# Keeping a quarter of the transposed adjacency rows between two graph layers, and moving four small steps of layer 2 from VectorE to ScalarE

### Which function is being tuned?

```python
def sensitivity(r, mu, sigma):                      # mu 1.0, sigma 0.5
    return jnp.exp(-(1.0 / r - 1.0 / mu) ** 2 / (2.0 * sigma * sigma))

def _L0_gnn_ref(z, dist_matrix, W, B):
    msg = z @ W + B
    weights = jnp.where(dist_matrix < 1.0, sensitivity(dist_matrix, 1.0, 0.5), 0.0)
    return weights @ msg

def _mamba(h, ...):                                 # D_INNER 256, D_STATE 16, D_CONV 4
    xz = h @ w_in
    xc, z = (xz[:, :D_INNER], xz[:, D_INNER:])
    xpad = jnp.pad(xc, ((D_CONV - 1, 0), (0, 0)))
    u = silu(sum((xpad[k:k + L] * conv_w[:, k] for k in range(D_CONV))) + conv_b)
    dbc = u @ w_xp
    dt = softplus(dbc[:, :DT_RANK] @ w_dt + b_dt)
    B, C = ...                                      # the other columns of dbc
    dA = jnp.exp(dt[:, :, None] * -jnp.exp(A_log)[None])
    dBu = dt[:, :, None] * B[:, None, :] * u[:, :, None]
    hst = dA * hst + dBu; ys = hst @ C              # a scan over rows
    return ((ys + u * D_skip) * silu(z)) @ w_out

h = relu(layernorm(x));  x = x + _L0_gnn_ref(h, adj, W, B)
h = relu(layernorm(x));  h = relu(adj @ h @ gcn_w + gcn_b)
h = layernorm(h) * ln_g + ln_b
return x + _mamba(h, ...)
```

### What was edited?

In layer 1, from group 1 on, the steps 2, 6, 10 and 14 transpose the tile before it is masked; VectorE copies the transposed tile from PSUM to a staging buffer in two halves, masks it from there into the buffer of edges, and ScalarE takes the logarithm from that buffer in one instruction. SyncE stores the staging buffer to DRAM (1 MB). These steps use a third PSUM slot for their first half. VectorE masks the plain tiles one step ahead. The layer norm of layer 1's result moves from VectorE to GpSimd. Layer 2 loads the stored tiles in those steps and multiplies from the slot, with neither transpose nor copy. In layer 2's preparation ScalarE takes four things from VectorE: applying the norm, the conv's unshifted tap with its bias, the copy of the projection out of PSUM, and 1+s of softplus (VectorE's last passes are regrouped).

```diff
+KEEP = 4
+KEPT = 2
+RAWS = K // KEEP
+
+
+def raw(g, k):
+
+    return k % KEEP == KEPT and not (isinstance(g, int) and g == 0)
+
+
+def raw_no(g, k):
+
+    return RAWS * (g - 1) + (k + KEEP - 1 - KEPT) // KEEP
+
+
+def plain_no(g, k):
+
+    if isinstance(g, int) and g == 0:
+        return k
+    return K + (K - RAWS) * (g - 1) + k - (k + KEEP - 1 - KEPT) // KEEP
...
+def pool_variance_steps(nc, stats, mean, var, diff):
+
+    return [
+        lambda: nc.gpsimd.tensor_tensor(mean, stats[:, :, 1], stats[:, :, 4], ALU.add),
+        lambda: nc.gpsimd.tensor_tensor(diff, stats[:, :, 1], stats[:, :, 4], ALU.subtract),
+        lambda: nc.gpsimd.tensor_tensor(var, stats[:, :, 2], stats[:, :, 5], ALU.add),
+        lambda: nc.gpsimd.tensor_scalar(mean, mean, 0.5, None, ALU.mult),
+        lambda: nc.gpsimd.tensor_scalar(diff, diff, 0.5, None, ALU.mult),
+        lambda: nc.gpsimd.tensor_tensor(diff, diff, diff, ALU.mult),
+        lambda: nc.gpsimd.tensor_scalar(var, var, 1.0 / D, EPS, ALU.mult, ALU.add),
+        lambda: nc.gpsimd.tensor_tensor(var, var, diff, ALU.add),
+    ]
...
+    stage = sb("stage", [P, 2, JB * GR])
...
-    turn_ps = ps[:, 0:4 * BANK].rearrange("p (s c) -> p s c", s=2)
+    turn_ps = [ps[:, 0:2 * BANK], ps[:, 2 * BANK:4 * BANK], ps[:, 6 * BANK:8 * BANK]]
...
+    def slot_of(g, k, s):
+
+        return turn_ps[2 if raw(g, k) and s == 0 else s]
...
+        def keep_raw(g, q):
+            n = RAWS * (g - 1) + q
+            sp.wait_ge(copied, 2 * n + 4)
+            sp.dma_start(rows_turned[g, q], stage[:, q % 2]).then_inc(raw_kept[q % 2], 16)
...
+                if k in (KEPT + 5, KEPT + 9, KEPT + 13):
+                    keep_raw(g, (k - KEPT - 5) // KEEP)
+                if k == KEPT + 1 and not (isinstance(g, int) and g == 1):
+                    keep_raw(g - 1, RAWS - 1)
...
+        def norm_group(g):
+            o = own * g + POOL_VARIANCE - 1 + NEWTON
+            for r in range(RB):
+                ins = nc.gpsimd.tensor_scalar(rows[:, r, :], x1[:, r, :], mean[:, r:r + 1], root[:, r:r + 1],
+                                              ALU.subtract, ALU.mult)
+            chain(ins, o + 1)
+
+            nc.gpsimd.tensor_scalar(h2[:, RB * g:RB * (g + 1), :], rows, 0.0, None, ALU.max).then_inc(h2_ready, 1)
+
+        for g in range(G):
+            variance(g)
+            newton(g)
+            norm_group(g)
+            pool.wait_ge(h2_ready, g + 1)
+            pool.sem_inc(rows_free, 1)
...
+            if raw(g, k):
+                act.wait_ge(raw_masked, raw_no(g, k) + 1)
+                e = edge[:, k % EDGES, :]
+                nc.scalar.activation(e, e, ACT.Ln, bias=TINY).then_inc(ln_done, 2)
+                return
...
             for k in range(K):
+                if raw(g, k):
+                    weigh(g, k - 2)
                 logarithm(g, k)
-                weigh(g, k - 2)
+                if not raw(g, k):
...
+        def mask_raw(g, k):
+            c, n = K * g + k, raw_no(g, k)
+            q = k // KEEP
+
+            dve.wait_ge(raw_kept[q % 2], 16 * (RAWS // 2 * (g - 1) + q // 2 + 1))
+            for s in range(2):
+                dve.wait_ge(turned, 2 * c + s + 1)
+                nc.vector.tensor_copy(stage[:, q % 2, s * 2 * BANK:(s + 1) * 2 * BANK], slot_of(g, k, s)
+                                      ).then_inc(copied, 1)
+
+            after(dve, mm_done, c - EDGES + 1)
+            dve.wait_ge(copied, 2 * n + 4)
+            a = stage[:, q % 2]
+            nc.vector.scalar_tensor_tensor(out=edge[:, k % EDGES, :], in0=a, scalar=1.0, in1=a, op0=ALU.is_lt,
+                                           op1=ALU.mult).then_inc(raw_masked, 1)
+
+        def mask_ahead(g, k):
+
+            ahead = k + 1 if k % KEEP != KEPT - 1 else k + 2
+            if ahead < K:
+                mask(g, ahead)
+            elif not (isinstance(g, int) and g == G - 1):
+                mask(g + 1, 0)
...
+                exponent(g, k - 2)
+                if k == LAG:
                     take_y(g - 1)
-                exponent(g, k - 2)
-                if k == LAG + 3:
+                if raw(g, k):
+                    mask_raw(g, k)
+                else:
+                    mask_ahead(g, k)
+                if k == LAG + 4:
                     add_x(g - 1)
-                if k == LAG + 4:
-                    variance(g - 1)
-                if k == LAG + 6:
-                    newton(g - 1)
-                if k == LAG + 7:
-                    norm_group(g - 1)
+
+        with dve.Fori(1, G - 1) as g:
+            group(g)
+        group(G - 1)
         exponent(G - 1, K - 2)
         exponent(G - 1, K - 1)
         take_y(G - 1)
         add_x(G - 1)
-        variance(G - 1)
-        newton(G - 1)
-        norm_group(G - 1)
...
-            c = K * g + k
-            pe.wait_ge(masked, c + 1)
+            c, n = K * g + k, raw_no(g, k)
+            if raw(g, k):
+                pe.wait_ge(adj_here[k % SLOTS], 16 * (K // SLOTS * g + k // SLOTS + 1))
+            else:
+                pe.wait_ge(masked, plain_no(g, k) + 1)
             for s in range(2):
 
-                after(pe, ln_done, 2 * c + s - 1)
+                if raw(g, k) and s == 0:
+                    pe.wait_ge(copied, 2 * n + 1)
+                elif s and k and raw(g, k - 1):
+                    pe.wait_ge(copied, 2 * n + 2)
+                elif s == 0 and k and raw(g, k - 1):
+                    pe.wait_ge(ln_done, 2 * (c - 2) + 1)
+                else:
+                    after(pe, ln_done, 2 * c + s - 1)
...
+    kept_rows = adj_slot[:, KEPT].rearrange("p r c -> p (r c)")
...
+                    elif raw(g, k):
+                        sp.wait_ge(mm_done, K * g + k - SLOTS + 1)
                     else:
-                        sp.wait_ge(turned, JB * (K * g + k - SLOTS + 1))
-                    sp.dma_start(adj_slot[:, k % SLOTS], adj_v[g, :, :, k * CW:(k + 1) * CW]
-                                 ).then_inc(adj_here[k % SLOTS], 16)
+                        back = 3 if isinstance(g, int) and (g == 0 or g == 1 and k < KEPT) else 2
+                        sp.wait_ge(turned, JB * (plain_no(g, k) - back))
+                    if raw(g, k):
+                        sp.dma_start(kept_rows, rows_turned[g, k // KEEP]).then_inc(adj_here[k % SLOTS], 16)
+                    else:
+                        sp.dma_start(adj_slot[:, k % SLOTS], adj_v[g, :, :, k * CW:(k + 1) * CW]
+                                     ).then_inc(adj_here[k % SLOTS], 16)
...
+            if k == 4:
+                act.wait_ge(mean_root, g)
+                for r in range(RB):
+                    ins = nc.scalar.activation(hn[:, r, :], hn[:, r, :], ACT.Identity, scale=root[:, r:r + 1],
+                                               bias=work[:, r:r + 1])
+                ins.then_inc(hn_ready, 1)
...
+                if q < H:
+                    nc.scalar.activation(conv[:, q, :], misc, ACT.Identity, scale=conv_w_sb[:, q, TAPS - 1:TAPS],
+                                         bias=conv_b_sb[:, q:q + 1])
                 dst = xc[:, q, HIST:] if q < H else zr[:, q - H, :]
                 nc.scalar.activation(dst, misc, ACT.Identity).then_inc(xz_ready, 1)
...
+                act.wait_ge(xp_ps, g)
+
+                after(act, dt_ps, H * (g - 1))
+                after(act, bc_stored, 16 * (g - 1))
+                nc.scalar.activation(xp[:, :], misc[0:BC + RANK, :], ACT.Identity).then_inc(xp_read, 1)
...
-                nc.scalar.activation(zr[:, :, :], sig[:, :, :], ACT.Ln, bias=1.0).then_inc(soft_ready, 1)
+                nc.scalar.activation(low[:, :, :], sig[:, :, :], ACT.Identity, bias=1.0).then_inc(soft_sum, 1)
+                act.wait_ge(soft_sum, g)
+                nc.scalar.activation(zr[:, :, :], low[:, :, :], ACT.Ln).then_inc(soft_ready, 1)
...
-                    if product_in(g):
-                        act.wait_ge(turned, JB * (K * g + k) + b + 1)
+                    if product_in(g) and not raw(g, k):
+                        act.wait_ge(turned, JB * plain_no(g, k) + b + 1)
...
-                for r in range(RB):
-                    ins = nc.vector.tensor_scalar(hn[:, r, :], hn[:, r, :], mean[:, r:r + 1], root[:, r:r + 1],
-                                                  ALU.subtract, ALU.mult)
-                ins.then_inc(hn_ready, 1)
+                nc.vector.scalar_tensor_tensor(out=work[:, :], in0=mean[:, :], scalar=-1.0, in1=root[:, :],
+                                               op0=ALU.mult, op1=ALU.mult).then_inc(mean_root, 1)
...
-                nc_first = nc.vector.tensor_scalar(conv[:, h, :], xc[:, h, 0:GR], conv_w_sb[:, h, 0:1],
-                                                   conv_b_sb[:, h:h + 1], ALU.mult, ALU.add)
-                chain(nc_first, o + TAPS * h + 1)
-                for t in range(1, TAPS):
+                for t in range(TAPS - 1):
...
-            if (k, last) == (11, False):
-
-                dve.wait_ge(xp_ps, g)
-
```

(147 more changed lines are left out.)

4 lines of the change are left out of this document (1 added, 3 removed).

### What does the profiler show before the change?

One profiled execution on the slowest core, in us unless ns is written; L12 is line 12 of the kernel. 1 busy time (PEld: TensorE's weight loads), 2 busy tenths in 40 slices (PEclk: granted clock), 3 DMA queues, 4 the chain that ended last, 5 costly groups with the idle time before them and its releaser, 6 DMA issues.

```text
span 3249.3 us, 42552 instructions
## 1 busy us (share of the span) xinstructions
PE 3057.6 (94%) x13504; PEld 1827.7 (56%) x13504; DVE 2776.2 (85%) x2520; ACT 2504.0 (77%) x2956; POOL 796.3 (25%) x600
## 2 busy tenths in 40 slices
PE   4999999999999999999999999999999999999865
PEld 4665555555555655555655555655556555565422
DVE  7988888888888888870169999999999999999987
ACT  5899999999999999993466666667666676666642
POOL 3400000000000000000024444444444444444444
PEclk9999999999999999999999999999999999999978
DMA  7576666666667666665576766667776777667522
GB/s 223 162 207 191 197 197 196 192 199 189 201 195 208 194 197 200 195 179 163 177 247 250 269 254 249 249 241 277 260 248 248 257 267 262 246 242 264 204 90 83
DMA packets 329551, 696.18 MB, mean 214 GB/s; under 512 B 13865, under 2 KB 48178, under 8 KB 313010
## 3 DMA queue, kind: packets, MB, share of 16 engines
q1 hardware_dynamic: 329394, 694.28, 65.2%
HBM read 684.79 MB, written 9.44 MB: 214 GB/s over the span
## 4 chain that ended last, share of the span: by engine, by line
PE 33%; issue 29%; ACT 16%; POOL 12%; DVE 8%; SPq 1%; DMA 1%; ACTq 0%; POOLq 0%; DVEq 0%
PE ps_layer L470 14%; POOL y L783 10%; ACT edge L275 7%; ACT edge L269 7%; PE ps_layer L1123 6%; PE ps_layer L458 6%; PE ps_layer L1109 4%; DVE hs L1057 3%; ACT edge L261 1%; DVE adj_slot L337 1%; PE ps_layer L1158 1%; POOL whole L794 1%; PE ps_layer L1166 1%; DMA adj_slot<-in_adj_dram 1%; SPq L182 0%
## 5 line engine op out<-in xcount | busy, mean ns | idle before, releaser
L470 PE MATMUL ps_layer<-edge,msg 128*128 128x512 f32 x2048 | 939.7, 603 | 34.7 <-DVE yt L349 33.3
L1123 PE MATMUL ps_layer<-whole,h 128*128 128x512 f32 x2048 | 968.7, 596 | 0.0
L946 ACT ACTIVATE whole<-ps_layer 128x512 f32<-128x512 f32 x1024 | 555.9, 594 | 533.9 <-PE ps_layer L1109 533.0
L343 DVE SCALAR_TENSOR_TENSOR edge<-edge 128x2048 f32<-128x2048 f32 x256 | 600.0, 2344 | 156.0 <-ACT edge L275 155.9
L783 POOL TENSOR_TENSOR y<-y,hc 128x1024 f32<-128x1024 f32 x224 | 528.2, 2358 | 780.2 <-DVE hc L1066 779.9
L1057 DVE TENSOR_TENSOR_SCAN hs<-da,state,ps_layer 128x512 f32<-128x512 f32 x512 | 626.1, 1264 | 52.6 <-ACT da L930 44.2
L1109 PEld LDWEIGHTS ps_layer<-ident,adj_slot 128*128 128x128 f32 x4096 | 480.4, 142 | 279.8 <-issue 257.9
L470 PEld LDWEIGHTS ps_layer<-edge,msg 128*128 128x128 f32 x2048 | 376.3, 194 | 420.3 <-issue 418.7
L337 DVE SCALAR_TENSOR_TENSOR adj_slot<-adj_slot 128x2048 f32<-128x2048 f32 x256 | 588.4, 2298 | 17.4 <-DMA adj_slot<-in_adj_dram 16.2
L458 PEld LDWEIGHTS ps_layer<-ident,adj_slot 128*128 128x128 f32 x4096 | 468.0, 143 | 176.0 <-issue 86.3
L1109 PE MATMUL ps_layer<-ident,adj_slot 128*128 128x128 f32 x4096 | 543.9, 277 | 11.3 <-issue 7.6
(11 more groups left out here) (93 smaller groups left out, 1369.4 us busy)
## 6 DMA issues: line engine op xcount, KB each, us to landing
adj_slot<-in_adj_dram SPq DMA_DIRECT2D x512, 1024.0 KB, 5.8
bc_sb<-bc_rows SPq DMA_DIRECT2D x128, 1024.0 KB, 6.4
x_both<-in_x_dram SPq DMA_DIRECT2D x16, 256.0 KB, 6.3
out_dram<-x_both SPq DMA_DIRECT2D x16, 256.0 KB, 6.1
og<-out_dram SPq DMA_DIRECT2D x16, 256.0 KB, 7.0
out_dram<-og SPq DMA_DIRECT2D x16, 256.0 KB, 11.9
bc_rows<-xp SPq DMA_DIRECT2D x16, 64.0 KB, 2.2
b_bc<-in_L_gnn_B_dram SPq DMA_DIRECT2D x1, 512.0 KB, 15.9
```

Of the source, the lines that this page charges most:

```text
L343: nc.vector.scalar_tensor_tensor(out=e, in0=e, scalar=2.0, in1=e, op0=ALU.subtract, op1=ALU.mult).then_inc(expo_done, 1)
L470: ins = nc.tensor.matmul(acc, msg[:, j, :], edge[:, k % EDGES, b * GR:(b + 1) * GR], start=(j == 0), stop=(j == N // P - 1))
L946: nc.scalar.activation(whole[:, k % 2, b, :], bank(b % 2), ACT.Identity).then_inc(kept, 1)
L1123: ins = nc.tensor.matmul(acc, h2[:, j, :], whole[:, k % 2, b, :], start=first, stop=last)
```

### How fast was the old version?

| what | value |
|---|---|
| time, median of 3 (range) | 3258.68 us (3256.77 to 3268.3) |
| profiled execution, its own time / its span | 3251.05 us / 3249.3 us |
| busy: TensorE, VectorE, ScalarE, GpSimd | 3057.6, 2776.2, 2504.0, 796.3 us |
| loads of adj | 512 of 1024 KB, 5.8 us from issue to landing |
| moved over the span | 696.18 MB, 214 GB/s |
| mean granted TensorE clock | 0.976 of full speed |

### What happened to the run time?

The kernel now needs 2.5% more time.

The changed kernel takes 3342.96 us (median of four runs, 3339.52 to 3348.36) beside 3261.1 us of the kernel before: ratio 1.025, 95% interval 1.0224 to 1.0276. It is slower by 82 us.

The account below looks back on a forecast made before the run. The prediction took ScalarE as busiest in layer 1 and VectorE, in place of TensorE, as layer 2's new limit. 3259 us, less 100 in layer 2, plus 3 in layer 1, gave near 3160 us, range 3105 to 3220.

Parts of the forecast that it names:

- Layer 1, said to cost 3 us at the likeliest: Layer 1 as a whole: a change of -5 to +25 us, likeliest near +3, with ScalarE's work hardly changed.
- the term of the norm's move from VectorE to GpSimd: Layer 1: the norm's exit frees some 3 us a group on VectorE, against 9.8 us a group for wider PSUM copies.
- The strongest way to the other side: Layer 1: a kept step stalls ScalarE by 2 us, over 60 steps 120 us, giving 3280 us; chance of slower 0.06.
- That VectorE had room for them: Layer 1: VectorE idled 10 us a group waiting for ScalarE, so the extra 6.5 us fits, with thin slack in kept steps.
- Layer 2, said to gain 100 us: Layer 2: fourteen groups give 88 us, the first group with preparation 8, the two last together 4: 100 us.
- what is left of VectorE's waits: Layer 2: about 3 us of waits a group beside VectorE's 92 us of work, so a group takes 95 us.
- The forecast's 6 us in fourteen groups: Layer 2: a group of about 101 us takes 6 us less, booked as 88 us over fourteen groups.

### Why was the prediction wrong?

The forecast was 3160 us, 100 us faster; the kernel became 82 us slower. The main cause is one wait of ScalarE in layer 1: once a group it stands about 6.7 us for GpSimd's variance, 100.7 us in 15 groups. With the root (the logarithm and exponential of the norm's variance) taken two steps later by ScalarE and nothing else changed, that wait was gone and the kernel took 3202.93 us instead of 3342.96, 1.8% faster than the kernel before (ratio 0.982, 0.9791 to 0.985).

**Layer 1, said to cost 3 us at the likeliest, cost 141.** The step that failed is the term of the norm's move from VectorE to GpSimd. It was booked as a gain of some 3 us a group for VectorE, and the other side of the move was not priced: eight dependent steps on GpSimd, between VectorE's statistics and a root at a fixed place in ScalarE's order, on the engine that was busy for 1132 of 1140 us. The page before had no row for those steps on GpSimd; VectorE's own took 0.16 to 0.17 us each, and GpSimd needs 0.19 to 0.23 us for one, 2.25 us for all eight, when VectorE is quiet. Among VectorE's passes of 2.28 us, four of the eight took 2.1 to 2.3 us in each of the 15 groups, so the chain lasted about 10 us, and ScalarE's work at hand covered only 3.4 of them. The change had also put the sum that starts the chain one step later (with the root left where it was), which ate slack that could have hidden some of it.

That GpSimd's step ends 0.06 us after VectorE's pass, again and again, reads as one engine waiting for the other's hold on SBUF. The Trainium skill says so (SBUF — State Buffer, "Who interferes with whom"): a VectorE instruction with two SBUF inputs contends with a GpSimd instruction that reads SBUF, the ports that the two share are an exclusive lock, and the order of issue decides which of them blocks. The trace agrees: VectorE's masks and squares read SBUF twice, and GpSimd's 0.20 us became 2.12. That the port and nothing else is the reason was not tested by a run; that the wait is the cause of the lost time was.

**The strongest way to the other side was named, with the wrong mechanism.** The prediction saw it in the kept steps (the steps 2, 6, 10 and 14, where VectorE copies and masks a transposed tile before ScalarE's logarithm): a stall of 2 us in each of 60, 120 us. That its 3280 us lies nearer to the measured time is luck. Kept steps did make ScalarE wait, 40.8 us in 31 of the 60, which is the other part of the 141 (100.7 + 40.8 = 141.5). They are not the main cause: with no kept steps at all in either layer, layer 1 still took 1546.5 us beside 1477.7 before, and ScalarE waited 78.0 us for the variance. With the wait for the variance out of the way layer 1 was 18 us longer than before, inside the -5 to 25 that were forecast for it, and 17.6 us of waits for kept steps' masks stood there. That VectorE had room for them was right. But the room for them is narrow: with the norm put back on VectorE they made ScalarE wait 64.3 us, and layer 1 took 1543.2. So the norm's move to GpSimd is not wrong in itself: with the root taken later it left the kernel at 3202.93 us, and without the move it took 3248.22. The place of the root in ScalarE's order made it expensive.

**Layer 2, said to gain 100 us, gained 52.5.** The mis-sized term is what is left of VectorE's waits. The prediction took 3.4 us a group off VectorE's work, which would make it the limit at 92 us, and added about 3 us of waits. The work was right: 95.6 us a group before, 92.2 after (means of 12 groups). The waits were not: they had been 5.7 us a group before and were 6.4 after, so a group took 98.6 us and not 95. (The forecast's 6 us in fourteen groups also make 84 us, not the 88 of its sum.)

Part of it lies in step 10, in which VectorE finishes u, the output of the conv, for TensorE and ScalarE: kept rows (the stored tiles that layer 2 loads back and neither transposes nor copies) take work out of that step, so both come early and wait over 3 us each. With the four small steps moved to ScalarE and no kept rows TensorE waited 10.1 us for u over the layer, with both 50.9 (33.2 before the change). Behind such a wait of 3.31 us TensorE's granted clock was 0.56 in the stretch that followed (mostly 1.2 GHz, not 2.4). Of two groups with the same work of VectorE and the same wait of 3.6 us, the one whose projection of u ran at 0.59 us a matmul took 96.0 us, with 3.2 us of idle time on VectorE, close to the forecast; the one that ran it at 1.06 us took 98.8. So 2.8 us a group go with the clock, and ten of twelve groups were of the slow kind: some 28 us, by this estimate, of the 47.5 that were missed. No run forced the clock, and where the rest went was not separated.

The four small steps moved to ScalarE did not eat the gain: alone they made layer 2 36 us shorter, kept rows alone 29, the two together up to 68 (single executions, and those of one kernel lie 9 to 16 us apart).

### What carries over to other kernels?

Before moving small steps off a full engine, follow their chain to the engine that consumes the result: what counts is the length of the chain on the new engine, beside the busiest neighbour, against the work that the consumer has in hand at that place. Where the consumer is the limit and works in order, put its instruction later (here two steps, 140 us) rather than make the chain faster. And when a transfer or copy is saved in steps that end in a wait, some of the saved time is given back in that wait; choosing the steps by what their end hangs on is the thing to try, which no run here did.

### What did the runs show of the hardware?

- GpSimd's instruction on 128x4 elements took 0.19 to 0.23 us alone and 2.1 to 2.3 us when it was issued just after VectorE had begun a 2.28 us pass with both inputs in SBUF, so its price is that of VectorE's instruction, not its own. VectorE's pass stayed at 2.27 to 2.29 us.
- The same code of layer 2 took 1719.1, 1704.2 and 1703.5 us in three kernels that differ only in layer 1 (the whole change, the root taken later, the norm on VectorE; one execution each). In the kernel with the later root, groups with a granted clock of 0.98 and 1.00 took about 96 us and groups with 0.97 about 98; two of them (from and to, length, then busy us and instructions of PE, PEld, DVE, ACT and POOL, clock, DMA share, GB/s):

```profile
2145.50:2241.90 96.40, 89.96 (x373) 50.62 (x372) 91.46 (x94) 64.16 (x111) 45.14 (x37) 1.00 0.73 267
...
2337.90:2436.00 98.10, 93.18 (x374) 51.65 (x373) 91.52 (x94) 64.64 (x111) 45.20 (x37) 0.97 0.72 263
```

VectorE has the same work in both, 91.5 us, and TensorE waited 3.5 and 3.6 us for u in step 10. The projection behind that wait took 0.59 us a matmul in the first and mostly 1.05 us in the second. With the whole change as it was, the two groups from 2269 to 2467 us had 0.97 and 99.0 us each. So the 15 us of layer 2 between the kernels go with how often TensorE drops to the lower clock. The drop came behind its idle time in step 10, but an idle time of the same length stood in the groups that were spared; why they were spared was not found out.
